# Own slots for B and C rows, a fourth decay buffer, and a softplus guarded on VectorE, in a language-model tower on one core

## The edit

- `SLOTS, AHEAD` = 4, 3 becomes `SLOTS, AHEAD, DECAYS` = 3, 3, 4: the decays get a fourth buffer. Rows of B and C get tensors of their own, three slots each (`b_rows`, `c_rows`). In SBUF the rows fall from 16 to 12 KB a partition, and the decays rise from 12 to 16.
- SP issues two DMAs of 256 KB a step in place of one of 512. The B row of step n waits for `dbu` of n-3 alone, the C row for the products of n-3 alone. B of a state is issued two states ahead of C.
- In the softplus, ACT's Square goes, and the logarithm's bias becomes the largest number below one in place of the smallest above it. POOL's two instructions go, and with them POOL's stream D. DVE makes `d_sp` = (e - 2) * e (`low`, one more instruction over 128x1024 elements, as soon as e is there) and takes the larger of -0.5 * `d_sp` and the logarithm in place of the smaller of two.
- All five strings of `ORDER` are written anew, for all 16 groups and without a repeated part.

```diff
-SLOTS, AHEAD = 4, 3
+SLOTS, AHEAD, DECAYS = 3, 3, 4
...
-    da = sb("decay", [128, AHEAD, HALVES, T])
-    rows = sb("bc_rows", [128, SLOTS, 2, T])
+    da = sb("decay", [128, DECAYS, HALVES, T])
+    b_rows, c_rows = (sb(x, [128, SLOTS, T]) for x in ("b_rows", "c_rows"))
...
-                    if n >= AHEAD:
-                        act.wait_ge(s["a_scan"], HALVES * (n - AHEAD + 1))
+                    if n >= DECAYS:
+                        act.wait_ge(s["a_scan"], HALVES * (n - DECAYS + 1))
...
-                link(act, af(e_sp, CE[:, :, :], ACT.Abs), "p_abs")
+                link(act, af(e_sp, CE[:, :, :], ACT.Abs), "p_ex")
                 link(act, af(e_sp, e_sp, ACT.Exp, scale=-1.0), "p_ex")
-                tick(af(d_sp, e_sp, ACT.Square, scale=3 ** -0.5, bias=col("series")), "p_lo")
-                tick(af(l_sp, e_sp, ACT.Ln, bias=col("over1")), "p_l1")
+                tick(af(l_sp, e_sp, ACT.Ln, bias=col("under1")), "p_l1")
...
-                        dve.wait_ge(s[f"a_row{n % SLOTS}"], 16 * (n // SLOTS + 1))
+                        dve.wait_ge(s[f"a_c{n % SLOTS}"], 16 * (n // SLOTS + 1))
...
+                dve.wait_ge(s["p_ex"], 2 * k + 2)
+                tick(stt(d_sp, e_sp, 2.0, e_sp, ALU.subtract, ALU.mult), "p_low")
+                yield
+                dve.wait_ge(s["p_low"], k + 1)
                 dve.wait_ge(s["p_l1"], k + 1)
-                dve.wait_ge(s["p_low"], k + 1)
-                tick(tt(l_sp, l_sp, d_sp, ALU.min), "p_k")
+                tick(stt(l_sp, d_sp, -0.5, l_sp, ALU.mult, ALU.max), "p_k")
...
-                    pool.wait_ge(s[f"a_row{n % SLOTS}"], 16 * (n // SLOTS + 1))
+                    pool.wait_ge(s[f"a_b{n % SLOTS}"], 16 * (n // SLOTS + 1))
...
-                link(pool, nc.gpsimd.tensor_scalar(d_sp, d_sp, SERIES, None, ALU.add), "p_cubic")
-                tick(nc.gpsimd.tensor_tensor(d_sp, d_sp, e_sp, ALU.mult), "p_low")
...
-                    if n >= SLOTS:
-                        sp.wait_ge(s["a_dbu"], n - SLOTS + 1)
-                        sp.wait_ge(s["a_hc"], HALVES * (n - SLOTS + 1))
-                    pair = rows_d[k % 2].rearrange("(a c s) t -> s a c t", a=1, c=2)[st]
-                    sp.dma_start(rows[:, n % SLOTS], pair.to_broadcast([128, 2, T])).then_inc(s[f"a_row{n % SLOTS}"], 16)
+                for k in (2 * g, 2 * g + 1):
+                    b_d, c_d = (rows_d[k % 2].rearrange("(c s a) t -> c s a t", c=2, a=1)[i] for i in (0, 1))
+                    for st in range(DS + 2):
+                        n = DS * k + st
+                        if st < DS:
+                            yield
+                            if st == 0:
+                                sp.wait_ge(s["p_wr"], 16 * k + 16)
+                            if n >= SLOTS:
+                                sp.wait_ge(s["a_dbu"], n - SLOTS + 1)
+                            sp.dma_start(b_rows[:, n % SLOTS], b_d[st, 0:1].to_broadcast([128, T])).then_inc(s[f"a_b{n % SLOTS}"], 16)
+                        if st >= 2:
+                            n -= 2
+                            yield
+                            if n >= SLOTS:
+                                sp.wait_ge(s["a_hc"], HALVES * (n - SLOTS + 1))
+                            sp.dma_start(c_rows[:, n % SLOTS], c_d[st - 2, 0:1].to_broadcast([128, T])).then_inc(s[f"a_c{n % SLOTS}"], 16)
```

More of the change, by code:

```diff
@@ L35 @@
 ROUND = 12582912.0
-SERIES = 0.8125
 BC = 2 * DS
@@ L724, in token @@
                 r = tok[:, 7:9]
-                link(act, af(nrm, nrm, ACT.Exp, scale=0.5), "t_nrm")
+                link(act, af(nrm, nrm, ACT.Exp, scale=0.5), "t_lr")
                 link(act, af(r, nrm, ACT.Ln, bias=col("small")), "t_lr")
@@ L1129, in scan @@
                         pool.wait_ge(s["p_dtu"], k + 1)
-                    pool.wait_ge(s[f"a_row{n % SLOTS}"], 16 * (n // SLOTS + 1))
+                    pool.wait_ge(s[f"a_b{n % SLOTS}"], 16 * (n // SLOTS + 1))
                     if n >= AHEAD:
                         pool.wait_ge(s["a_scan"], HALVES * (n - AHEAD + 1))
-                    b = rows[:, n % SLOTS, 0:1].to_broadcast([128, HALVES, T])
-                    tick(nc.gpsimd.tensor_tensor(dbu[:, n % AHEAD], dtu[:, k % 2], b, ALU.mult), "a_dbu")
-            def pre(d, g):
-                yield
-                pool.wait_ge(s["p_lo"], 2 * g + d + 1)
-                link(pool, nc.gpsimd.tensor_scalar(d_sp, d_sp, SERIES, None, ALU.add), "p_cubic")
-                tick(nc.gpsimd.tensor_tensor(d_sp, d_sp, e_sp, ALU.mult), "p_low")
+                    row = b_rows[:, n % SLOTS:n % SLOTS + 1].to_broadcast([128, HALVES, T])
+                    tick(nc.gpsimd.tensor_tensor(dbu[:, n % AHEAD], dtu[:, k % 2], row, ALU.mult), "a_dbu")
             def gather(g):
@@ L1159, in gather @@
                         in_offset=bass.IndirectOffsetOnAxis(ap=idx2[:, j:j + 1], axis=0)).then_inc(s[f"t_emb{j}"], 16)
-            def both(g):
-                yield from pre(0, g)
-                yield from pre(1, g)
-            drive("POOL", A=each(scan), P=each(gather), D=each(both))
+            drive("POOL", A=each(scan), P=each(gather))
             for j in range(SEQS):
```

176 lines of the change are left out of this document (117 added, 59 removed).

## The computation

```
xi = silu(conv(x @ in_x) + b);  z = x @ in_z
dt, B, C = split(xi @ x_proj)
dt = softplus(dt @ dt_w + dt_b)
for t:  h = exp(dt[t] * A) * h + (dt[t] * xi[t]) * B[t]
        y[t] = sum over the 16 states of h * C[t]
y = (y + xi * Dskip) * silu(z)
out = y @ out_proj
```

## The kernel as it stood

| what | before |
|---|---|
| median of three runs, lowest and highest | 3996.34 us; 3980.95 to 3997.95 |
| the profiled execution: its time, its span | 3997.05 us, 3995.0 us |
| DVE busy | 3466.6 us, 87% of the span |
| PE busy | 3152.8 us, 79% |
| ACT busy | 2891.6 us, 72% |
| POOL busy | 1531.3 us, 38% |
| granted TensorE clock, mean | 0.885 of full speed |

### Its profile

One profiled execution on the slowest core, in us unless ns is written; L12 is line 12 of the kernel. 1 busy time (PEld: TensorE's weight loads), 2 busy tenths in 40 slices (PEclk: granted clock), 3 DMA queues, 4 the chain that ended last, 5 costly groups with the idle time before them and its releaser, 6 DMA issues.

```text
span 3995.0 us, 31171 instructions
## 1 busy us (share of the span) xinstructions
PE 3152.8 (79%) x8712; PEld 1357.8 (34%) x8728; DVE 3466.6 (87%) x4622; ACT 2891.6 (72%) x3785; POOL 1531.3 (38%) x708
## 2 busy tenths in 40 slices
PE   5666778878787878888787887878788787877797
PEld 3233233333333324333332433333343333322232
DVE  1399999999899998989999899989999999999932
ACT  2546686878778787878778787887878788766432
POOL 0345444444434443443434344343434434343300
PEclk8756889989898999989899998989899798988897
DMA  1233343434434343433434344333434344334310
GB/s 62 54 107 84 104 109 102 126 88 114 114 102 123 91 126 88 120 108 104 120 83 128 87 120 107 111 117 95 127 91 120 97 111 122 88 120 120 101 48 11
DMA packets 200829, 404.56 MB, mean 101 GB/s; under 512 B 17744, under 2 KB 26064, under 8 KB 200400
## 3 DMA queue, kind: packets, MB, share of 16 engines
q1 hardware_dynamic: 198608, 398.38, 36.8%
q0 software_dynamic: 2048, 4.20, 0.6%
HBM read 387.58 MB, written 14.94 MB: 101 GB/s over the span
## 4 chain that ended last, share of the span: by engine, by line
PE 31%; ACT 29%; DVE 26%; issue 12%; DMA 1%; POOL 1%; DVEq 0%; SPq 0%; ACTq 0%; another core or an unknown queue 0%; POOLq 0%
DVE states L859 7%; ACT decay L642 6%; ACT L642 6%; PE bank_a L506 6%; PE bank_b L517 5%; DVE states L865 5%; ACT L638 4%; ACT tok L642 4%; ACT last L642 3%; ACT middle L642 3%; DVE y_sum L870 3%; PE bank_a L458 2%; PE bank_p L415 1%; PE bank_p L358 1%; PE bank_c L577 1%
## 5 line engine op out<-in xcount | busy, mean ns | idle before, releaser
L1134 POOL TENSOR_TENSOR dbu<-dtu,bc_rows 128x1024 f32<-128x1024 f32 x512 | 1240.3, 2425 | 1962.5 <-DMA bc_rows<-bc_scratch 976.7
L859 DVE TENSOR_TENSOR_SCAN states<-decay,dbu 128x512 f32<-128x512 f32 x1024 | 1370.2, 1382 | 31.1 <-ACT decay L642 25.1
L506 PE MATMUL bank_a<-middle,experts 128*128 128x512 f32 x1024 | 596.3, 666 | 245.5 <-ACT middle L642 240.3
L642 ACT ACTIVATE middle<-bank_a,columns 128x512 f32<-128x512 f32 x608 | 417.9, 687 | 413.2 <-PE bank_a L506 342.2
L642 ACT ACTIVATE decay<-dt,neg_a 128x508 f32<-128x508 f32 x1024 | 662.7, 707 | 16.1 <-DVE states L859 12.9
L517 PE MATMUL bank_b<-middle,experts 128*128 128x512 f32 x1024 | 573.0, 643 | 56.7 <-DVE middle L1041 56.4
L865 DVE TENSOR_TENSOR states<-states,bc_rows 128x512 f32<-128x512 f32 x960 | 611.3, 680 | 0.4
L870 DVE TENSOR_TENSOR y_sum<-y_sum,states 128x512 f32<-128x512 f32 x960 | 610.1, 675 | 0.5
L642 ACT ACT_TABLE_LOAD x446 | 572.2, 1283 | 39.4 <-PEq L281 16.8
L506 PEld LDWEIGHTS bank_a<-middle,experts 128*128 128x128 f32 x1024 | 183.2, 203 | 583.6 <-ACT middle L642 385.9
L642 ACT ACTIVATE last<-bank_c 128x512 f32<-128x512 f32 (+2 forms) x320 | 201.8, 633 | 238.7 <-PE bank_c L533 67.5
(11 more groups left out here) (206 smaller groups left out, 4148.0 us busy)
## 6 DMA issues: line engine op xcount, KB each, us to landing
bc_rows<-bc_scratch SPq DMA_DIRECT2D x512, 512.0 KB, 5.0
experts<-ew SPq DMA_DIRECT2D x128, 512.0 KB, 6.3
comb_rows<-comb_scratch SPq DMA_DIRECT2D x128, 256.0 KB, 5.2
h_scratch<-tok SPq DMA_DIRECT2D x16, 256.0 KB, 2.5
x_scratch<-xin SPq DMA_DIRECT2D x16, 256.0 KB
xr<-x_scratch SPq DMA_DIRECT2D x16, 256.0 KB, 6.5
h<-h_scratch SPq DMA_DIRECT2D x16, 256.0 KB, 6.6
out<-last SPq DMA_DIRECT2D x16, 256.0 KB, 5.3
```

The source lines that it names most:

```text
L506: tick(mm(A, EW[:, e % 2, 128 * c:128 * c + 128], s_xn, start=True, stop=True), "e_h")
L642: return nc.scalar.activation(out, in_, func, **more)
L859: tick(nc.vector.tensor_tensor_scan(hs[:, h, ::step], da[:, n % AHEAD, h, ::step], dbu[:, n % AHEAD, h, ::step], 0.0, ALU.mult, ALU.add), ...
L1134: tick(nc.gpsimd.tensor_tensor(dbu[:, n % AHEAD], dtu[:, k % 2], b, ALU.mult), "a_dbu")
```

## On the chip

Faster: a run takes 2.5% less time than it did.

The changed kernel takes 3895.32 us (median of 4 runs, 3893.86 to 3897.32) against 3989.36 for the kernel before on the same chip (4 runs, 3980.95 to 3997.95): a ratio of 0.9747, 95% interval 0.9723 to 0.9772. It is faster, by 94 us where 31 were forecast.

What follows compares the result with a forecast made beforehand. VectorE (DVE) was taken to bound the middle stretch, from first to last scan; terms -125 -13 -12 -12 +39 +92 summed to -31 us, from 3997 to 3966 us, range 3880 to 4055 (the forecast's own 3930 to 4000).

Steps and rivals of the forecast that it cites:

- Idle for PE, ACT and the rest of DVE's waits: Other moves in the order: 195 us of DVE's middle-stretch waits, and PE and ACT idle, taken as unchanged.
- Scans, -125: VectorE's scans held by a running `dbu`: with rows in own slots, excess falls from 169 to 44 us, saving 125.
- The boundary, +92: Start of each group, 15 times: 1.9 us idle and 4.2 us of held scans, adding 92 us.
- `low` +39: VectorE's new softplus product: 32 more instructions over 1024 elements at 1.213 us, adding 39 us.
- the minimum -13: VectorE's softplus minimum, 32 times, held by GpSimd's series: 15 us of excess, of which 13 saved.
- waits for POOL and decays -12 each: VectorE's waits: half of 24.0 us for POOL's softplus saved, and 12 of 25.1 us for decays by the fourth buffer.
- ACT 0: ScalarE: Square saves 36 us, 53 more table loads cost 68; net +32 us costed at 0.
- C: Rival, chance 0.13: PE and ACT results less ready for a faster DVE; 3998, up to 4030 us.
- A: Rival, chance 0.20: POOL is past its three `dbu` before DVE reaches the boundary; 3874 to 3930 us.
- B: Rival, chance 0.17: the chain from `xin` reaches each group boundary late and DVE stands there; 4084 us.
- D: Rival, chance 0.07: the lock moves to other VectorE steps with two SBUF inputs, each held up to 1.28 us; 4131 us.
- E: Rival, chance 0.05: B rows queue on SP behind other streams' waits and stay late; 4091 us.

Runs made afterwards that it cites:

- The guard alone: The kernel before with only the softplus change: Square, GpSimd's two operations and minimum go, VectorE's product and maximum come; order of before: 3969.5 us, ratio 0.9950.
- the run that takes the held pairs away: The changed kernel with one more GpSimd wait: from the second group on, a group's second and third `dbu` wait for the previous state's scans: 3940.0 us.

## Review

### Why the prediction was wrong

**The bound of the middle stretch.** "DVE idles there for 244 us, 15.3 for each of 16 groups, so DVE is the bound of that stretch, and what changes there is read from DVE's own time and waits": this is the step that failed, and the sum, which adds terms of VectorE one to one, fell with it. Its terms for the parts of the change, without the order, come to -123 us; with the order of before the parts were worth -25. Something else held a group at 228.7 us, with 209.6 us of VectorE's work in it as with 204.0. It goes with ScalarE's table loads, since without them the same kernel's group falls to 221.1. That it is a loop of ScalarE and TensorE over the experts' matmuls and Gelus is argued from TensorE's waits; how far TensorE's repeating clock holds the period is open. The rows for it were in the profile before: 245.5 us of TensorE waiting, nearly all of it for the experts' Gelus, and a chain that lay on VectorE for only 26% of the span. A busy share of 93% says that an engine has little room, not that its work can be subtracted from the time.

**Idle for PE, ACT and the rest of DVE's waits, taken as unchanged.** This is the second step that failed, and the larger one. Under the old strings the idle time rose by two thirds of what the busy time lost (528 to 586 us in the span, with all parts); the new strings took it down to 474. The prediction's last sign of being wrong named just this, idle far from 244 us by the order alone, and its sum gave it nothing. The order was priced at +92 by the boundary alone and is worth -70, three quarters of the gain. The guard alone is worth -21; the rows alone, with or without the fourth buffer, +7 to +9.

**Luck.** The parts came out 98 us worse than their sum and the order 162 better. Two errors of opposite sign made the miss as small as 63 us, and put the time inside the stated range.

**Scans, -125.** Right as a size: 129 us with the order of before (1024 x (1382 - 1256)). With the new order the mean of a scan fell to 1311 ns; the forecast's 107 us of excess would have made 1322, not "about 1325". Worthless as a term: the rows alone moved the time by +7 us, and with the loads gone by -66.

**The boundary, +92.** Right in pattern, wrong in count: `dtu` and the first scan follow each other, with one short step between, at eight boundaries and not at 15, so by its own price it was 49 us. It too was charged in full; the run that takes the held pairs away is slower.

**`low` +39, the minimum -13, waits for POOL and decays -12 each, ACT 0.** 39.2 us and 15.5 us of busy time as forecast, 748 loads against 747. Of the 24.0 us of waiting for POOL 17.7 became a wait for ACT, not half, and the waits for decays rose to 30.5. The fourth buffer was worth nothing where it could be tried alone. The guard together was forecast at +14 and is worth -21: GpSimd's two instructions also made `dbu` late and held scans, which I had counted only under the rows.

**The rivals.** C, which had other engines give back what VectorE gained, is what happens under the old strings (two thirds of 84 us given back), but I gave it 0.13 and let it end at 3998 to 4030, since I had charged the boundary beside it; its 4030 also leaves out the 32 of ACT that it had just added. A named a time near the result (3874 to 3930), and GpSimd is past its three `dbu` at some boundaries, as in group 6. But there VectorE waits 15.20 us for TensorE, and the gain came by the order as a whole. B, D and E did not come about. The range of 3880 to 4055 held the result; the forecast's own, 3930 to 4000, did not.

### What to carry to other kernels

Where two things hold a group at about the same length, a cost that is plain in one of them can be worth nothing alone: measure the period of a steady group, relieve each by a crude kernel, then both, before pricing any term. Where the order on each engine is written out, ask of a new order first how far it pulls apart the steps that wait for each other across engines; here that was three quarters of the gain. Excess inside instructions, such as a scan held by a lock, is busy time that may be standing in for a wait.

### What the runs showed of the hardware

A GpSimd fill of the same 128x1024 tile held no scan: 1213 ns a scan with it, 1311 with the product of two SBUF inputs. The fill is shorter, too (0.95 us against 2.43), so it meets fewer scans; but in the kernel before with the fill 39 scans ran beside a fill alone for over 0.2 us, and they took 1225 ns on the mean and 1234 at most. The rule in the Trainium skill (SBUF — State Buffer, Who interferes with whom) sets apart GpSimd instructions that read SBUF from those that only write it; these two runs agree.

Less TensorE work left the kernel before slower. With 3/8 of the work of the second expert matmuls gone TensorE was busy for 3070 us instead of 3153, the mean granted clock fell from 0.885 to 0.866 of the upper level, the untouched first expert matmuls went from a mean of 666 to 694 ns, and the time rose by 0.67%. The first matmuls and the shortened second ones, against the rows of before in the result's section:

```profile
L506 PE MATMUL bank_a<-middle,experts 128*128 128x512 f32 x1024 | 624.0, 694 | 292.9 <-ACT middle L643 288.5 <-DMA experts<-ew 2.7
L518 PE MATMUL bank_b<-middle,experts 128*128 128x256 f32 (+1 forms) x1024 | 403.4, 478 | 64.9 <-DVE middle L1042 59.5 <-ACT middle L643 5.3
```

The windows of the steady groups, before and with the shorter matmuls:

```profile
1513.00:2666.20 1153.20, 944.62 (x2711) 405.53 (x2715) 1070.38 (x1437) 918.36 (x1197) 478.09 (x220) 0.92 0.41 108
```

```profile
1523.50:2681.50 1158.00, 920.41 (x2715) 417.74 (x2715) 1069.63 (x1436) 917.97 (x1196) 480.18 (x220) 0.90 0.39 108
```

TensorE idles longer in each group there (47.5 us against 41.7), and its clock stands at the lower of its two levels (1.2 GHz against 2.4) for more of the time (a mean of 0.90 in place of 0.92). That the lost clock is the whole of the 25 us is argued, not shown.
